# Two rstd powers, a weight reduction and one small matmul placed earlier in a feed-forward stage

## The edit

On GpSimd both powers of a block stand ahead of the residue of tile 1 instead of tile 2. On VectorE the reduction of the ternary weights becomes the first work of block 0; it stood behind the norm of the next block. On TensorE the matmul that totals the sums stands one step earlier, behind `down(3)` instead of `down(4)`.

```diff
             def body(b, behind, ahead):
                 for m in range(HC):
                     at = HC * b.n + m
-                    if m == 2 and behind:
+                    if m == 1 and behind:
                         norm_2(b.last())
                     if m == HC // 2 and not ahead:
                         ternary_inverse_std(pool, w, Block(0, 0, 0, w.base))
-                    if m == 2 and ahead:
+                    if m == 1 and ahead:
                         norm_1(b.next())
                     pool.wait_ge(f.h_round, at + 1)
...
             def body(b, behind, ahead):
                 if behind:
                     sums(b.last())
+                if not behind:
+                    ternary_sums_on_vector(dve, w)
                 if ahead:
...
                     aggregate_1(dve, f, b.next())
                     apply_1(dve, f, b.next())
-                if not behind:
-                    ternary_sums_on_vector(dve, w)
                 if behind:
                     apply_2(b.last())
...
                     down(b, m - 2)
-                    if m == HC - 2 and not behind:
+                    if m == HC - 3 and not behind:
                         ternary_weights_on_tensor(pe, w)
```

## The computation

```python
# inside the second cross-attention, hidden width 1024
x = _layernorm(query + attn_out, ln1_g, ln1_b)
ffn = jax.nn.gelu(x @ W1 + b1, approximate=False) @ W2 + b2
return _layernorm(x + ffn, ln2_g, ln2_b)
...
# the next feed-forward
def ternary_quant(w):
    scale = 1.0 / jnp.clip(jnp.mean(jnp.abs(w)), 1e-05)
    wq = jnp.clip(jnp.round(w * scale), -1.0, 1.0) / scale
    return w + jax.lax.stop_gradient(wq - w)
h = layer_norm(x, ln1_g, ln1_b)
h = jnp.einsum('bsd,hd->bsh', h, ternary_quant(w1)) + b1
```

## Baseline

| | before |
|---|---|
| median of 3 runs | 1282.42 us (1281.4 to 1285.26) |
| the profiled execution | 1282.42 us, its span 1280.6 us |
| mean granted TensorE clock | 0.979 |
| PE busy | 1189.9 us, 93% of the span |
| DVE busy | 1002.2 us, 78% |
| ACT busy | 771.1 us, 60% |
| POOL busy | 659.3 us, 51% |
| the chain that ended last | PE 70%, DVE 12%, issue 7%, ACT 5%, POOL 4%, DMA 1% |

### Profiler output for the unedited kernel

The page is one execution under the profiler, slowest core; times in us unless marked ns, Lnnn a source line. Parts: engine busy times, 40 slices in busy tenths (PEclk is TensorE's granted clock), DMA queues, the critical chain, the costliest instruction groups (busy, mean ns, idle before and its releaser), DMA issues.

```text
span 1280.6 us, 27101 instructions
## 1 busy us (share of the span) xinstructions
PE 1189.9 (93%) x9168; PEld 1097.9 (86%) x9169; DVE 1002.2 (78%) x2107; ACT 771.1 (60%) x1487; POOL 659.3 (51%) x755
## 2 busy tenths in 40 slices
PE   5999999989888999999799999999999998799997
PEld 4888888879877999999788888888799997678877
DVE  5788888867787676666688888887987876888886
ACT  4677776758645555555477777766444445466663
POOL 4333333323203655554687777631554654578786
PEclk9899999989999999999899999999999999899999
DMA  3121211123200433334543333302000000000000
GB/s 100 52 53 52 53 52 52 39 65 102 80 2 26 114 105 103 108 101 108 116 70 64 64 65 60 60 23 94 23 2 0 0 0 1 1 26 25 25 25 34
DMA packets 72317, 68.66 MB, mean 54 GB/s; under 512 B 26624, under 2 KB 64256, under 8 KB 72000
## 3 DMA queue, kind: packets, MB, share of 16 engines
q1 hardware_dynamic: 58112, 47.60, 12.7%
q0 software_dynamic: 12576, 18.62, 7.7%
q10 hardware_dynamic: 1568, 1.68, 0.5%
HBM read 44.00 MB, written 18.61 MB: 49 GB/s over the span
## 4 chain that ended last, share of the span: by engine, by line
PE 70%; DVE 12%; issue 7%; ACT 5%; POOL 4%; DMA 1%; SPq 0%; ACTq 0%; DVEq 0%; POOLq 0%
PE PSUM L731 12%; PE PSUM L733 12%; PE PSUM L732 11%; PE PSUM L782 6%; PE PSUM L803 6%; PE PSUM L791 4%; PE PSUM L746 2%; PE PSUM L801 2%; PE PSUM L2667 2%; PE PSUM L2668 2%; PE PSUM L758 1%; PE PSUM L2659 1%; PE PSUM L2648 1%; PE PSUM L2647 1%; PE PSUM L1855 1%
## 5 line engine op out<-in xcount | busy, mean ns | idle before, releaser
L2099 POOL TENSOR_TENSOR s_f_h_lo<-s_f_h,s_f_h_hi 128x512 fp32r<-128x512 f32 x64 | 90.0, 1414 | 106.9 <-ACT s_f_h_hi L2049 106.4
L1278 POOL DMA_INDIRECT s_m_tile_x<-normed_x,s_tokens x78 | 95.5, 1224 | 77.0 <-DVE s_tokens L1569 55.5
L803 PEld LDWEIGHTS PSUM<-s_a_v_diagonal,s_a_prob_t 128*128 128x128 f32 x1024 | 126.8, 193 | 0.0
L803 PE MATMUL PSUM<-s_a_v_diagonal,s_a_prob_t 128*128 128x36 f32 x1024 | 125.9, 269 | 0.0
L947 POOL DMA_INDIRECT s_x<-sorted_y,s_slots x60 | 95.4, 1590 | 47.9 <-DMA s_x<-sorted_y,s_slots 31.3
L430 DVE TENSOR_REDUCE s_a_row_max<-PSUM 128x8 f32<-128x640 f32 x128 | 104.3, 815 | 12.8 <-PE PSUM L782 9.6
L670 ACT ACTIVATE s_a_prob_t<-PSUM 128x640 f32<-128x640 f32 x128 | 89.4, 699 | 32.9 <-PE PSUM L791 31.2
L437 DVE TENSOR_TENSOR s_a_less<-PSUM,s_a_row_max 128x640 f32<-128x640 f32 x128 | 105.0, 820 | 3.6 <-issue 0.2
L653 ACT ACTIVATE s_a_prob<-s_a_less 128x512 f32<-128x512 f32 x128 | 80.5, 629 | 45.2 <-DVE s_a_less L437 44.8
L782 PE MATMUL PSUM<-s_a_kd,s_a_q_hi 64*128 64x320 f32 x512 | 90.9, 360 | 15.2 <-DVE s_a_q_lo L400 13.4
L2043 ACT ACTIVATE s_f_h<-PSUM,s_cols 128x512 f32<-128x512 f32 x64 | 44.0, 688 | 90.2 <-PE PSUM L733 82.1
(11 more groups left out here) (314 smaller groups left out, 4283.6 us busy)
## 6 DMA issues: line engine op xcount, KB each, us to landing
sorted_y<-s_m_tile_y SPq DMA_DIRECT2D x39, 256.0 KB
s_a_kd<-s_a_k_parts SPq DMA_DIRECT2D x256, 20.0 KB
s_x<-x SPq DMA_DIRECT2D x16, 256.0 KB, 2.8
s_a_ctx<-ctx SPq DMA_DIRECT2D x32, 128.0 KB
s_moe_raw<-moe_w SPq DMA_DIRECT2D x16, 256.0 KB
normed_x<-s_m_xn SPq DMA_DIRECT2D x16, 256.0 KB, 3.3
y<-s_x SPq DMA_DIRECT2D x16, 256.0 KB, 2.1
s_late_raw<-moe_w SPq DMA_DIRECT2D x11, 256.0 KB, 3.0
```

The costliest lines, as they stand in the source:

```text
L803: last = pe.matmul(a.o_ps[:, 2 * c:2 * c + 2, :], a.prob_t[j % 2][:, c, :], v[:, j // BT, 0, 2 * c:2 * c + 2], start=False, stop=c == PC - ...
L1278: pool.indirect_dma_start(m.tile_x[n % 2][:, t, :], None, d["normed_x"], bass.IndirectOffsetOnAxis(ap=tokens[:, BT * n + t:BT * n + t + 1] ...
L2099: pool.tensor_tensor(f.h_lo[m % 4][:], f.h[m % 4][:], f.h_hi[m % 4][:].bitcast(F32), ALU.subtract).then_inc(f.h_split, 1)
```

## Measured

New time over old: 1.0138, so slower.

The changed kernel took 1300.22 us (median of four runs, 1296.25 to 1309.81) against 1283.09 us for the kernel before in the same rounds, 17.1 us more. The ratio over all runs on record, 29 of them of the changed kernel, is 1.0138, 95% interval 1.0108 to 1.0169. It is slower by 1.4%. The prediction said 1293.5 us, and its range ended at 1298: the direction was right, the size was not.

What follows compares the result with a forecast made beforehand. The prediction took TensorE as the bound in the eight blocks of the first feed-forward. Its terms, 5.4 + 3.0 + 5.5 - 2.6 = +11.3 us, gave about 1293.5 us, range 1288.5 to 1298.

Steps and rivals of the forecast that it cites:

- Block 0, the wait: First feed-forward, block 0: the first power waits for the 4.47 us weight reduction, so TensorE waits 6.5 us for tile 1's residue.
- Block 0, the sum: First feed-forward, block 0: the 6.5 us wait, less what two later TensorE waits shrink, costs about 5.4 us.
- Block 0, the later waits: First feed-forward, block 0: two later waits of TensorE, 0.54 and 1.99 us, shrink by about 1.1 us.
- Block 1: First feed-forward, block 1: TensorE waits 3.5 us for tile 1's residue behind the powers, less 0.5 us, so 3.0 us.
- Blocks 2 to 6: Five steady blocks: two powers and a short variance wait push the second residue late, 1.1 us each, 5.5 us together.
- The last block: Last block of the first feed-forward: VectorE's 2.60 us idle for the power is given back, about -2.6 us.

## Afterwards

### Why the direction was right and the size was wrong

The main cause of the loss is that GpSimd works through its queue in order. Work that is not ready (the two small powers) was put ahead of work that TensorE needs soon (the low part of hidden tile 1, which GpSimd forms by a subtraction and which is called its residue here), so TensorE stood for it once in each of blocks 0 to 6, 13.6 us in all, against 2.0 us of such waits before. The total inside the feed-forward is 15.8 us. With the two powers alone moved it is 11.7 us; with the weight reduction and its total alone moved, 4.65 us.

The forecast, 11.3 us more, was too small because its sum had no term for the slower matmuls behind a long wait of TensorE: they cost 2.2 us in block 0 and 1.6 us in block 1. Two smaller terms were wrong too: later waits in block 0 that were to shrink by 1.1 us gave back 0.6 us less than that, and the last block gave back 1.4 us instead of 2.6.

**Block 0, the wait: right.** The prediction said that the first power must now wait for VectorE's weight reduction of 4.47 us, and that TensorE would stand 6.5 us for the residue behind it. The trace shows 6.51 us. With the powers alone moved TensorE's wait in this block was 2.16 us, so the reduction in front of the power accounts for 4.35 of the 6.51.

**Block 0, the sum: wrong, 5.4 us forecast, 7.98 measured.** The term for the matmuls behind the wait was missing. TensorE had been idle for 6.51 us, and then the granted clock was 0.50, that is 1.2 GHz instead of 2.4, from 904.96 to 909.40; 4.44 us at half speed cost 2.2 us more than at full. With 27 unused matmuls in the idle time, 6.42 us of them, the clock stayed at 1.00 and the block was 1.68 us shorter. All five waits of 3.3 to 6.5 us that were left idle, in four traces, were followed by a clock of 0.50, and this filled one was not. So the idle time is what lowers the clock here. The Trainium skill, "TensorE: Matmul & The Clock Gate", "What's actually happening", gives the same two states in general: 1.2 GHz for an idle array and 2.4 GHz for a busy one. The trace agrees, with 0.50 and 1.00.

**Block 0, the later waits: wrong.** They were to shrink by about 1.1 us. One of 0.54 us went away, the other stayed (1.99 before, 1.96 after). VectorE's chain of weight codes starts with the total of the weight sums, which TensorE makes with a small matmul, and it has the residue of the next tokens in its middle, which needs transposes by TensorE. TensorE, behind its wait, made both late: VectorE stood 6.01 us for the total and 2.02 us for the residue, at 922.20. So TensorE's delay could not hide behind VectorE's, because VectorE's own work waited for TensorE. In the kernel before, the same two steps of VectorE, the start of the codes and the residue, waited 1.04 us and not at all:

```profile
906.19 0.16 DVE L2404 TENSOR_SCALAR s_t_size<-PSUM 128x2 f32<-128x2 f32 x1 [1.04 <-PE PSUM L2386]
...
911.98 1.22 DVE L2143 TENSOR_TENSOR s_f_x_lo<-PSUM,s_f_x_hi 128x1024 fp32r<-128x1024 f32 x1
```

**Block 1: the mechanism right, the size wrong, 3.0 us forecast, 4.22 measured.** The powers came ahead of the residue of tile 1 and TensorE waited 3.32 us for it (3.5 forecast), and a later wait of 0.50 us went away. The rest is the clock again: 0.50 from 936.88 to 940.04, 1.6 us lost. With the powers alone moved, TensorE's wait of 2.16 us in block 0 was followed by no slow matmul, while its wait of 3.33 us in block 1 was followed by about 5.8 us at 0.50, and that block took 27.50 us instead of 26.29. So the price behind the same wait differs from trace to trace.

**Blocks 2 to 6: right.** 1.1 us each, 5.5 together, was forecast from the two powers of 1.0 and 1.1 us and the slack of tile 1; 5.03 was measured, with the clock at full. The waits read 0.71 to 0.83 us, and the loss is about 1.0 us for each block because matmuls that overlap when nothing waits do not overlap across the wait: in one of these blocks the two starts around it are 1.10 us apart, in the kernel before 0.23.

**The last block: right in kind, 2.6 us forecast, 1.40 measured.** The earlier power took away VectorE's wait of 2.60 us, and with it TensorE's wait of 1.51 us for a residue. But VectorE's four following instructions then ran beside three GpSimd residues instead of two: they took 4.79 us together, up from 3.66. Beside three residues three of the four took 1.5 us and one 0.48; beside two residues, in the kernel before, two took 1.4 to 1.5 us and the others under 0.5. So 1.1 us of the 2.6 went back. With this one power moved, in the last block alone, the stretch was shorter by the same 1.39 us and the four instructions again took 4.79 us. The Trainium skill, "SBUF — State Buffer", "SBUF: two separate sides", says that a VectorE instruction with two inputs in SBUF and a GpSimd instruction that reads SBUF lock each other out for a whole instruction. These rows agree with it: the VectorE instruction reads two tiles, as many of them were slow as there were residues beside them, and 1.5 us is about the length of a residue (1.44). No run here took the residues away altogether.

**What is left.** The terms that stood in the sum gave 11.3 us. The two half-clock stretches (2.2 and 1.6), the later wait that did not shrink (0.6) and the smaller return of the last block (1.2), less 0.5 in the steady blocks and 0.2 in block 1's wait, make it 16.2, near the 15.8 of the trace. The sum of the prediction, added to the 1282.42 us of the kernel before, is 1293.7 and not 1293.5; with 15.8 us in it the forecast would have been 1298.2 us.

In the profiled pair 2.25 us more came before the feed-forward, where the code is the same. About 1 us of it was there by 700 us; ScalarE had waited 1.96 us for a weight load at 621. The other 1.2 us came just ahead of the feed-forward. Two idle times of TensorE of 0.97 and 1.11 us stand there in every one of the six traces. In the changed kernel, in the one with the powers alone moved and in the one with the unused matmuls in the wait of block 0, the clock then fell to 0.50 for about 3 us. In the kernel before, with the reduction and its total alone moved and with the power of the last block alone moved it stayed at 1.00. PE and the stretch behind it in the changed kernel, then the same stretch in the kernel before:

```profile
873.59 0.48 PE L801 MATMUL PSUM<-s_a_v_diagonal,s_a_prob_t 128*128 128x144 f32 x2 [0.97 <-DVE s_a_o L447]
877.21 0.48 PE L801 MATMUL PSUM<-s_a_v_diagonal,s_a_prob_t 128*128 128x144 f32 x2 [1.10 <-DVE s_a_o L447]
```

```profile
878.50:881.70 3.20, 3.20 (x18) 2.54 (x17) 0.56 (x3) 1.58 (x4) 0.00 (x0) 0.52 0.11 15
```

```profile
876.25:879.45 3.20, 3.20 (x28) 2.68 (x29) 1.72 (x4) 1.59 (x4) 0.00 (x0) 1.00 0.02 5
```

What decides it is not shown. The medians of whole runs, against 1284.95 us for the kernel before, are 11.9 us more with the powers alone moved (11.7 inside the feed-forward), 4.7 with the reduction and its total alone (4.65) and 15.8 with the unused matmuls (15.2). They show no effect outside the feed-forward, but their 95% intervals reach 3 to 7 us to each side, and the kernel before by itself took between 1280.93 and 1292.3 us in 19 runs.

### What to carry to other kernels

On an in-order engine, moving a small instruction earlier moves its wait ahead of everything behind it: compare the time at which its input is ready with the time at which the next instruction's consumer wants the result, block by block, the first block separately. For a wait of TensorE of the size seen here, add a term for the half clock behind it: behind the wait of 6.5 us it was 2.2 us, and behind waits of 3.3 us it was 1.6 us in one trace and up to 2.9 in others (3.2 to 5.8 us at half clock). When a neighbour engine is started earlier, look at what it will then run beside.

### What the runs showed of the hardware

- After idle times of TensorE of 3.3, 3.7 and 6.5 us, matmuls of 256 columns took 0.41 us instead of 0.28 at a granted clock of 0.50, for 3.2 to 5.8 us. After 2.16 us, and after the 0.7 to 0.8 us of the steady blocks, they did not.
- The length of one idle time does not decide it: ahead of the feed-forward the clock fell to 0.50 behind idle times of only 0.97 and 1.11 us in three traces, and stayed at 1.00 behind the same two in the other three.
- The length of the half-clock stretch is not given by the wait: the same 3.3 us wait in block 1 was followed by 3.2 us of it in the changed kernel, by about 5.8 us with the powers alone moved and by about 5.5 us with the wait of block 0 filled (27.50 and 27.37 us for the block instead of 26.29).
- Matmuls whose result nobody reads, 6.42 us of them in a 6.5 us gap, kept the clock at 1.00. They gained 1.68 us in that block and cannot remove the gap.
- VectorE instructions with two inputs in SBUF (128 x 256) took 0.48 us alone and 1.5 us beside a GpSimd residue, one for each residue: three slow ones beside three residues, two beside two.
